# Transposes by DMA in place of TensorE, aggregated normalisation statistics and a new loop order in a Perceiver block

**Profile.** The page is one execution under the profiler, slowest core; times in us unless marked ns, Lnnn a source line. Parts: engine busy times, 40 slices in busy tenths (PEclk is TensorE's granted clock), DMA queues, the critical chain, the costliest instruction groups (busy, mean ns, idle before and its releaser), DMA issues.

```text
span 1620.9 us, 45468 instructions
## 1 busy us (share of the span) xinstructions
PE 1523.8 (94%) x16068; PEld 1318.5 (81%) x16068; DVE 1374.7 (85%) x2719; ACT 1195.2 (74%) x2684; POOL 703.5 (43%) x1134
## 2 busy tenths in 40 slices
PE   3889999999999999999999999999999999999843
PEld 2768788888988888888888888898888889888632
DVE  5768989898998989899898989889898989989564
ACT  4666677878777787878777787877778787877433
POOL 3224372734436272543636263453627354353320
PEclk9999999999999999999999999999999999999876
DMA  6221010101101010110102020110101011000000
GB/s 153 73 72 60 21 54 21 60 21 34 35 15 58 21 60 21 41 40 15 47 21 60 21 60 21 34 31 17 60 21 60 21 34 46 15 28 9 14 14 7
DMA packets 59696, 61.40 MB, mean 38 GB/s; under 512 B 5648, under 2 KB 56976, under 8 KB 59536
## 3 DMA queue, kind: packets, MB, share of 16 engines
q1 hardware_dynamic: 59536, 58.92, 12.5%
HBM read 50.51 MB, written 4.19 MB: 34 GB/s over the span
## 4 chain that ended last, share of the span: by engine, by line
PE 89%; DVE 5%; ACT 4%; POOL 2%; issue 1%; SPq 0%; DMA 0%; DVEq 0%; POOLq 0%; ACTq 0%
PE bank L911 53%; PE bank L981 7%; PE bank L956 7%; PE bank L1007 5%; PE bank L1079 3%; PE bank L1051 3%; PE bank L1097 2%; PE bank L1059 2%; PE bank L1086 2%; PE bank L1069 1%; PE bank L1040 1%; PE bank L1024 1%; PE bank L1092 1%; ACT E L617 1%; PE bank L934 0%
## 5 line engine op out<-in xcount | busy, mean ns | idle before, releaser
L503 POOL TENSOR_TENSOR E<-E,rden 128x512 f32<-128x512 f32 x256 | 265.8, 1041 | 560.5 <-DVE rden L717 560.3
L911 PE MATMUL bank<-pT_hi,c_hi 128*128 128x256 f16 x1024 | 279.7, 273 | 9.9 <-ACT E L617 8.2
L911 PE MATMUL bank<-c_hi,qp_hi 128*128 128x256 f16 x1024 | 281.2, 275 | 3.4 <-DVE qp_lo L696 3.2
L911 PE MATMUL bank<-c_lo,qp_hi 128*128 128x256 f16 x1024 | 281.2, 275 | 0.0
L911 PE MATMUL bank<-c_hi,qp_lo 128*128 128x256 f16 x1024 | 281.1, 275 | 0.0
L911 PE MATMUL bank<-pT_hi,c_lo 128*128 128x256 f16 x1024 | 279.4, 273 | 0.0
L911 PE MATMUL bank<-pT_lo,c_hi 128*128 128x256 f16 x1024 | 279.3, 273 | 0.0
L593 ACT ACTIVATE o_hi<-bank 128x512 f16<-128x512 f32 x256 | 153.4, 600 | 143.2 <-PE bank L911 141.1
L617 ACT ACTIVATE E<-bank,nmax 128x256 f32<-128x256 f32 x512 | 238.7, 481 | 15.7 <-DVE nmax L712 15.4
L590 ACT ACTIVATE pT_hi<-bank 128x512 f16<-128x512 f32 x256 | 152.9, 597 | 105.4 <-PE bank L981 105.3
L696 DVE TENSOR_TENSOR o_lo<-bank,o_hi 128x512 f16<-128x512 f32 x256 | 174.7, 687 | 36.5 <-ACT o_hi L593 33.5
(11 more groups left out here) (183 smaller groups left out, 4127.5 us busy)
## 6 DMA issues: line engine op xcount, KB each, us to landing
cst<-in_ctx_n SPq DMA_DIRECT2D x64, 256.0 KB, 2.8
cst<-in_ctx_t SPq DMA_DIRECT2D x64, 256.0 KB, 3.6
xin<-in_x SPq DMA_DIRECT2D x16, 256.0 KB, 3.4
x<-in_x SPq DMA_DIRECT2D x16, 256.0 KB, 3.2
kd<-k SPq DMA_DIRECT2D x128, 32.0 KB, 2.0
out_dram<-yo SPq DMA_DIRECT2D x16, 256.0 KB, 3.0
sT<-in_wq SPq DMA_DIRECT2D x4, 256.0 KB, 8.3
o_hi<-in_wkT SPq DMA_DIRECT2D x4, 256.0 KB, 5.9
```

The source lines that it names most:

```text
L503: pool.tensor_tensor(E[:, slot], E[:, slot], rden[:, slot, :].unsqueeze(2).broadcast_to([P, 2, NK]), ALU.mult).then_inc(scaled, 1)
L911: last = pe.matmul(o, a, b, start=(k == 0), stop=(k == n - 1))
```

**Starting point.**

- median of 3 runs: 1619.7 us (1619.23 to 1621.31)
- profiled execution, its own time: 1622.69 us
- its span in the profile: 1620.9 us
- mean granted TensorE clock: 0.975
- busy: PE, weight loads, DVE, ACT, POOL: 1523.8, 1318.5, 1374.7, 1195.2, 703.5 us
- chain of waits: share of PE: 89%
- bytes moved by DMA: 61.40 MB

**Task.**

```python
x = x + xattn(_layernorm(x), ctx)          # 16 heads of 64
x = x + attn(_layernorm(x))                # 16 heads of 16
x = x + ffn(_layernorm(x))                 # hidden size 1024

def xattn(x1, x2):
    q = x1 @ Wq
    k, v = jnp.split(x2 @ Wkv, 2, axis=-1)
    attn = softmax(einsum('bhid,bhjd->bhij', q, k) * 64 ** -0.5)
    return einsum('bhij,bhjd->bhid', attn, v) @ Wo + bo     # heads merged

def attn(x):
    q, k, v = x @ Wq.T, x @ Wk.T, x @ Wv.T                 # heads split
    a = softmax(einsum('bhqd,bhkd->bhqk', q, k) * 256 ** -0.5 * dist_w)
    o = einsum('bhqk,bhkd->bqhd', a, v)                    # heads merged
    return (o - mean(o)) * rsqrt(var(o) + 1e-5) * gamma + beta

def ffn(x):
    h = bit_linear(x, w1)                                  # act_quant, weight_quant
    h = silu(depthwise_conv1d(h, conv_w, conv_b))
    return bit_linear(h, w2)
```

**Modification.** Every T, A2, F2, lnT, AT and F5 (transposes on TensorE) goes, with the evictions of its PSUM bank. In their place the values are split into f16 halves in SBUF first, hi on ScalarE and lo on GpSimd, and one DMA transpose from the SyncE queue turns both halves at once: sixteen DT, three nD and two F5 of 256 KB and two AD of 512 KB in an iteration. E has four buffers instead of two, the split values have two and the transposed values four. Cross-attention's PV follows its S by more steps. The scaling on GpSimd is two tensor_scalar instead of one tensor_tensor. The mean and variance of a normalisation are joined by two bn_aggr on VectorE in place of nine small operations on GpSimd. ORDER is a new list; the tail's lists get the new events. Quantising the feed-forward weights moves behind F4 and F6 of iteration 1.

```diff
-E = sb("E", [P, 2, 2, NK], F32)
-pT_hi, pT_lo = sb("pT_hi", [P, 2, 2, QH * S], F16), sb("pT_lo", [P, 2, 2, QH * S], F16)
+E = sb("E", [P, NE, 2, 2, P], F32)                       # NE, NP, NT = 4, 2, 4
+prob = sb("prob", [P, NP, 2, 2, 2, P], F16)
+pT = sb("pT", [P, NT, 2, 2, QH * S], F16)
...
 # SyncE
+elif k == "DT":
+    sp.wait_ge(p_low, 16 * i + (e[1] + 1))
+    if it.key != 0 or e[1] >= NT:
+        sp.wait_ge(full, it.pv_full(e[1] - NT))
+    sp.dma_start_transpose(pT[:, e[1] % NT].rearrange("p h t (j q) -> p (h t j) q", j=2),
+                           prob[:, e[1] % NP].rearrange("p h t j k -> p (h t j k)")).then_inc(pT_in[e[1] % NT], 16)
+elif k == "F5":                                          # nb -> nT, 128x1024 bf16, two in an iteration
+elif k == "nD":                                          # halves -> turned[c], 128x1024 f16, c in "XAF"
+elif k == "AD":                                          # pa -> p2, 128x2048 f16, two in an iteration
...
 # GpSimd
 def inverse_root(c, n):
-    # nine small tensor_tensor on the halves' statistics, pow(-0.5), two more
+    pool.wait_ge(aggregated[c], n + 1)
+    pool.tensor_tensor(z["rstd"], z["mv"][:, :, 1], eps[:], ALU.add).then_inc(steps_of[c], 1)
+    pool.tensor_tensor(z["rstd"], z["rstd"], neghalf[:], ALU.pow).then_inc(steps_of[c], 1)
+    for t in range(2):
+        last = pool.tensor_scalar(z["nmr"][:, t:t + 1], z["mv"][:, t, 0:1], z["rstd"][:, t:t + 1], -1.0, ALU.mult, ALU.mult)
 def scale(idx, slot):
-    pool.tensor_tensor(E[:, slot], E[:, slot], rden[:, slot, :].unsqueeze(2).broadcast_to([P, 2, NK]), ALU.mult)
+    for j in range(2):
+        last = pool.tensor_scalar(E[:, slot, :, j, :], E[:, slot, :, j, :], rden[:, slot, j:j + 1], 1.0, ALU.mult, ALU.mult)
+elif k == "PL":
+    pool.wait_ge(p_high, 16 * i + (e[1] + 1))
+    pool.tensor_tensor(flat(prob[:, e[1] % NP, 1]), flat(E[:, e[1] % NE]), flat(prob[:, e[1] % NP, 0]), ALU.subtract)
+elif k == "nL":                                          # rows - halves hi, 128x512
+elif k == "AL":                                          # W - pa hi, 128x1024
...
 # ScalarE
-elif k == "T":
-    act.activation(pT_hi[:, e[1] % 2], two(bank[:]), ACT.Copy).then_inc(hi_ready, 1)
+elif k == "PH":
+    act.wait_ge(scaled, 16 * i + (e[1] + 1))
+    if it.key > 0 or e[1] >= NP:
+        act.wait_ge(*pT_landed(i, e[1] - NP))
+    act.activation(flat(prob[:, e[1] % NP, 0]), flat(E[:, e[1] % NE]), ACT.Copy).then_inc(p_high, 1)
 elif k == "EX":
+    if it.key > 0 or (it.key == 0 and e[1] >= NE):
+        act.wait_ge(p_low, 16 * i + (e[1] + 1 - NE))
...
 # VectorE
+def norm(c, n):
+    for t in range(2):
+        last = dve.bn_aggr(z["mv"][:, t, :], z["bn"][:, t, :])
-elif k == "T":
-    low(pT_lo[:, e[1] % 2], two(bank[:]), pT_hi[:, e[1] % 2]).then_inc(moved_d, 1)
...
 # TensorE
-elif k == "T":
-    pe.wait_ge(scaled, 16 * i + (s + 1))
-    for kt in range(2):
-        for j in range(2):
-            last = pe.transpose(bank[:, kt * 256 + j * P:kt * 256 + (j + 1) * P], E[:, s % 2, j, kt * P:(kt + 1) * P], ident[:])
 elif k == "PV":
-    whole(("T", s))
+    pe.wait_ge(*pT_landed(i, e[1]))
```

More of the change, by code:

```diff
@@ L108, with last_pv @@
 WEIGHTS = {
[1 row of a table removed]
+    (0, 0): [("WQ", 3), ("LW", 0)],
     (0, 2): [("W", 0), ("LW", 1)], (0, 6): [("W", 1), ("LW", 2)], (0, 10): [("W", 2), ("LW", 3)],
[2 rows of a table removed]
-}
-PROLOGUE = [("X1",), ("PAD",), ("WQ", 0), ("WK", 0), ("X1a",), ("lnT",), ("q", 0), ("C0", 0), ("WQ", 1), ("qp", 0, 0), ("qp", 0, 1),
-            ("q", 1), ("qp", 0, 2), ("qp", 0, 3), ("WK", 1), ("WQ", 2), ("S", 0), ("C0", 1), ("EX", 0), ("RC", 0),
-            ("C0", 2), ("qp", 1, 0), ("WK", 2), ("WK", 3)]
+    (1, 0): [("W", 3)],
+}
+QUANTIZE = {
+    ("F4", 1, 1): [("WS", 3), ("WT", 3), ("WU", 3), ("LW", 4), ("W", 4)],
+    ("F6",): [("WS", 4), ("WT", 4), ("WU", 4)],
+}
+PROLOGUE = [("X1",), ("LN", "X"), ("PAD",), ("WQ", 0), ("WK", 0), ("X1a",), ("nH", "X"), ("nL", "X"), ("nD", "X"), ("q", 0), ("C0", 0), ("WQ", 1), ("qp", 0, 0), ("qp", 0, 1),
+            ("q", 1), ("qp", 0, 2), ("qp", 0, 3), ("WK", 1), ("WQ", 2), ("S", 0), ("C0", 1), ("EX", 0), ("RC", 0),
+            ("C0", 2), ("qp", 1, 0), ("WK", 2), ("WK", 3), ("C0", 3)]
+STEP = ("S", "EX", "RC", "PH", "PL", "DT", "PV")
+def last_pv(c):
+    k = 4 * c + 3
+    return ("PV", k if ("PV", k) in ORDER else k - STEPS)
 def present(e, i):
@@ L123, in present @@
     k = e[0]
[L124 to L129, removed]
+    if k in STEP:
+        return 0 <= i + e[1] // STEPS < NG
     if k in ("qp", "q"):
         return cross and (e[1] < 4 or nxt)
+    if k in ("nH", "nL", "nD"):
+        return {"X": nxt, "A": prev, "F": ffn}[e[1]]
+    if k == "LN":
+        return {"X": nxt, "A": prev, "O": prev, "F": ffn}[e[1]]
     if k in ("lnT", "X0", "X1", "X1a", "LX"):
@@ L148, in events @@
             out.append(e)
-            if e[0] == "T":
+            if e[0] == "DT":
                 out += WEIGHTS.get((i, e[1]), [])
+        elif i == 1:
+            out += QUANTIZE.get(e, [])
     return out
@@ L188, in n_moved_a, with _after, after_in @@
 def n_moved_a(e):
-    return {"EX": 1, "F4b": 2, "F5": 1}.get(e[0], 0)
+    return {"EX": 1, "F4b": 2}.get(e[0], 0)
+def _after(l, e):
+    return sum(n_full(x) for x in l[l.index(e) + 1:])
+AFTER_F6 = {2: _after(LISTS[2], ("F6",)), NG - 1: _after(LISTS[2], ("F6",)),
+            NG: _after(LISTS[NG - 1], ("F6",)), NG + 1: _after(LISTS[NG], ("F6",))}
+def after_in(key, e):
+    l = LISTS[{2: 2, NG - 1: 2, NG: NG - 1, NG + 1: NG}[key]]
+    return sum(n_full(x) for x in l[l.index(e) + 1:])
+AFTER_F3 = {k: after_in(k, ("F3", 3)) for k in (2, NG - 1, NG, NG + 1)}
 class Iteration:
@@ L224, in thru, with pv_full @@
         return self.before(f, sum(f(x) for x in self.events[:n + 1]))
+    def pv_full(self, k):
+        if ("PV", k) in self.events:
+            return self.thru(n_full, ("PV", k))
+        return self.thru_last(n_full, ("PV", k + STEPS))
     def bank(self, e):
@@ L262, in bank_free @@
             found.setdefault(f, []).append(sum(f(y) for y in l[l.index(release_event(x)) + 1:]))
[L263 to L266, removed]
+    return [(f, it.before(f, -min(after))) for f, after in found.items()]
 def program(nc, x, ctx_n, ctx_t, wq, wkT, wv, wo, bo, w2q, w2k, w2v, gamma, beta, w1T, w2T, cw, cb, dist, out):
@@ L286, in program @@
         dw = sb("dw", [P, S], F32)
-        ident, identb = sb("ident", [P, P], F32), sb("identb", [P, P], BF16)
+        ident = sb("ident", [P, P], F32)
         magic = sb("magic", [P, 1], F32)
-        neg1, deps, fourd, neghalf = (sb(n, [P, 2], F32) for n in ("neg1", "deps", "fourd", "neghalf"))
-        wsum, wsc, winv = sb("wsum", [P, 2], F32), sb("wsc", [P, 2], F32), sb("winv", [P, 2], F32)
+        eps, neghalf = sb("eps", [P, 2], F32), sb("neghalf", [P, 2], F32)
+        wstat = sb("wstat", [P, 6], F32)
+        wsum, wsc, winv = wstat[:, 0:2], wstat[:, 2:4], wstat[:, 4:6]
         cst = sb("cst", [P, 2, 2, 2, 256], F32)
@@ L358, in program @@
         x_in, xn_done, xres_in, xres_b = sem("x_in"), sem("xn_done"), sem("xres_in"), sem("xres_biased")
-        max_done, exp_done, rden_done, scaled = sem("max_done"), sem("exp_done"), sem("rden_done"), sem("scaled")
+        max_done, rden_done, scaled = sem("max_done"), sem("rden_done"), sem("scaled")
+        p_high, p_low, pT_in = sem("p_high"), sem("p_low"), [sem(f"pT_in{n}") for n in range(NT)]
+        sp_passed, pool_passed = sem("sp_passed"), sem("pool_passed")
         st_ready = {c: sem(f"stats_ready{c}") for c in "XAOF"}
         rs_ready = {c: sem(f"norm_ready{c}") for c in "XAOF"}
+        aggregated = {c: sem(f"aggregated{c}") for c in "XAOF"}
         steps_of = {c: sem(f"steps{c}") for c in "XAOF"}
+        rows_hi, rows_lo, rows_in = ({c: sem(f"{n}{c}") for c in "XAF"} for n in ("rows_hi", "rows_lo", "rows_turned"))
         padded, an_done, x1_beta = sem("padded"), sem("an_done"), sem("x1_beta")
@@ L374, in program, with pT_landed, nth, rows_read @@
         two = lambda t: t.rearrange("p (k t) -> p k t", k=2)
+        def pT_landed(i, k):
+            return pT_in[k % NT], 16 * (STEPS // NT) * i + 16 * (k // NT + 1)
+        def nth(it, c):
+            return {"X": it.i + 1 if it.key >= 0 else 0, "A": it.i - 1, "F": it.i - 2}[c]
+        def rows_read(it, c):
+            before = {"F": (), "A": (("F", -1), ("X", 1)), "X": (("A", 0), ("X", 1)), "O": (("X", 2), ("A", 0))}[c]
+            return next((rows_lo[p], it.i + n) for p, n in before
+                        if p == "X" and c != "O" or ("nL", p) in it.events)
+        def halves_read(it, c):
+            p = {"F": "X", "A": "F", "X": "A"}[c]
+            if c == "F" and it.key >= NG:
+                p = "A"
+            elif ("nD", p) not in it.events and c != "F":
+                p = "X"
+            return rows_in[p], 16 * {"F": it.i + (1 if p == "X" else -1), "A": it.i - 1 if p == "F" else it.i + 1,
```

(184 more changed lines are left out.)

117 lines of the change are left out of this document (52 added, 65 removed), and 63 rows, old and new, of tables (LAST, ORDER, WEIGHTS).

**After the run.** The kernel now needs 7.9% less time.

The kernel now takes 1491.63 us (median of 4, 1489.69 to 1494.1); the kernel before took 1619.47 us beside it. The ratio is 0.9212, 95% interval 0.9194 to 0.9231: 128 us less, against a forecast of 1485 us and a range of 1435 to 1630. The profiled execution took 1489.69 us and its span is 1487.9.

What follows compares the result with a forecast made beforehand. TensorE was taken to bound the kernel where the change acts: 1619.7 less 16 x 10.9 us is 1445, and with stalls of about 20 to 40 and 15 for the tail it is 1485 us, range 1435 to 1630.

Steps and rivals of the forecast that it cites:

- TensorE bounds the kernel, and 10.9 us of it go in each iteration: Loop iteration: TensorE is busy all 92.99 us; removing transposes takes off 10.9 us and leaves 82.1.
- Three engines above 80% will cost 2 to 3 us an iteration in stalls: Loop: three engines above 80% and longer waits for each value cost an estimated 2 to 3 us an iteration.
- The serial chains of the last iterations add 15 us: Last iterations, where chains are serial: 15 us added, an estimate.
- The engines' loads after: ScalarE unchanged, VectorE about 70, GpSimd 65 us: Loop: ScalarE trades evictions for same-size copies, VectorE loses sixteen subtractions to some 70 us, GpSimd takes them, reaching 65.
- Transposes one at a time at 4 us would make it slower: Loop: 25 serial DMA transposes take 100 us against 93, kernel ends near 1730 us; chance of slower 0.18.

**Why the total was forecast well, and which of its steps missed.**

The main cause of the outcome is the TensorE time that the transposes took. In the loop TensorE was busy all of an iteration's 92.99 us before and is busy all of its 81.51 us now. With as many transposes put back on TensorE as discarded work, and everything else as changed, an iteration took 92.99 us again and the kernel 1660.75 us, 169 more than the changed one. That is 43 us more than the kernel before (39 between the profiles' spans): what the change adds at equal TensorE time, and by the stores it lies outside the loop. The gain of 128 us is what is left of the one after the other.

The forecast was 1485 us: 1445 with the removed TensorE time, some 25 of stalls and 15 for the end.

- *TensorE bounds the kernel, and 10.9 us of it go in each iteration.* Right: an iteration lost 11.48 us. Much of the difference stands in the chain of waits before: thirteen of the sixteen softmax transposes took 0.44 us, but three took 0.58 or 0.59, and with all pieces as they stand there the sum is 11.4.

```profile
840.05 0.59 PE bank L981 x4
...
844.23 0.59 PE bank L981 x4
...
914.07 0.58 PE bank L981 x4
```

- *Three engines above 80% will cost 2 to 3 us an iteration in stalls.* Wrong for the loop: TensorE waited for nothing in twelve iterations, with VectorE busy 72.1, ScalarE 71.2 and GpSimd 65.5 us of 81.51. Those shares, 80 to 88%, brought no stall here. By the forecast's own numbers GpSimd's 65 of 82.1 us were 79%. The sum was also off: 2 to 3 us over sixteen iterations are 32 to 48 us, not the 20 to 40 that it took, and would have given 1492 to 1508.
- *The serial chains of the last iterations add 15 us.* Too small, and only half of the place. At equal TensorE time the last part was 22.6 us longer and the start, which the sum did not name, 15.9. Issuing the nine transposes of the last two iterations twice cost 28.8 us more, 3.2 us each: there the time from issue to landing, 3.1 us or more, stands in the open, where TensorE and two evictions had done the work in place. How much of the 22.6 us is TensorE's lower granted clock there was not tried. At the start, one transpose of the first group stood behind the input loads in the same queue; done on TensorE instead, it gave back 11 of the 15.9 us. Where the other 5 go was not tried.
- The two misses nearly cancel, and that is luck: the sum allowed 20 to 40 us for stalls in the loop and 15 for the end, and what came is none in the loop and about 40 at the two ends. The total was near partly for a wrong reason.
- *The engines' loads after: ScalarE unchanged, VectorE about 70, GpSimd 65 us.* Measured 71.2 (73.7 before), 72.1 and 65.5. For GpSimd that is partly luck: a softmax split took 1.22 us and not 1.07, so sixteen of them 19.5 us and not 17, and the lighter statistics, which the forecast left out, made up for it. With the old statistics GpSimd was busy 69.4 us.
- *The statistics* had no term at all. Joined on GpSimd as before, with the rest changed, the kernel took 1514.12 us: 22 us of the gain hang on that small part. Before, TensorE waited for nothing in the loop and GpSimd was busy 43.5 of 92.99 us. With the splits moved to GpSimd and the old joining on it as well, it is busy 69.4 us of an iteration of 82.85, and TensorE waits about 1 us in an iteration for halves that come from GpSimd. So GpSimd at 65.5 us had little to spare, be it in busy time or in how late its values may come.
- *Transposes one at a time at 4 us would make it slower,* the forecast's main risk. They overlap: each lands after 3.1 us and the next can start after some 1.5. But the room is smaller than the DMA's busy share of 0.56 suggests. With 39 transposes in an iteration instead of 23 it took 86.49 us, with the 16 DMA engines busy 0.79 and the SyncE queue waiting for only 14 us of it, where it had waited for 32 of 81.51. That the queue sets the pace there is a reading of the trace; no run shows it.

That the new loop order was needed to keep TensorE busy behind the DMA was not tried; the run with TensorE's time put back shows only that the order gave nothing by itself.

**What to carry to other kernels.**

Where one engine is busy all the time in the loop, count what leaves it; then ask what each moved piece costs where nothing hides it, at the start and at the end. Here a transpose by DMA cost no time in the deep pipeline, where its queue had room, and nearly its whole landing in a serial chain. So the first group may keep the old way, which gave 13 us here; the same for the last groups was not tried. An engine that takes over the moved work can hold up the others while a sixth of its time is still idle, and small operations on it are then worth taking away.

**What the runs showed of the hardware.**

A DMA transpose of 256 KB from SBUF to SBUF lands after 3.1 us, like a plain load from HBM, but holds the issuing queue for 1.23 us where a plain load holds it about 0.4 in the loop.

VectorE's subtraction of a constant from 128x1024 values, f32 to bf16, is the same instruction before and after, with both tiles in SBUF; its mean went from 749 to 1210 ns, and its median from 690 to 920, as GpSimd's busy share went from 43 to 71%. From the groups by line and the view of that tile, first of the kernel before, then of the kernel after (in the view of the tile min/median/max in ns):

```profile
L846 DVE TENSOR_SCALAR nb<-nf 128x1024 bf16<-128x1024 f32 x32 | 24.0, 749 | 1.6 <-ACT nf L655 1.6
L846 DVE TENSOR_SCALAR nb<-nf x32: 682/690/1990, 284.5 to 1610.9; 128x1024 bf16<-128x1024 f32 x32
```

```profile
L966 DVE TENSOR_SCALAR nb<-nf 128x1024 bf16<-128x1024 f32 x32 | 38.7, 1210 | 4.3 <-DMA nT<-nb 3.9
L966 DVE TENSOR_SCALAR nb<-nf x32: 683/920/1752, 283.6 to 1476.4; 128x1024 bf16<-128x1024 f32 x32
```

Operations that read PSUM kept their times (the low half of the attention's output took 687 and 684 ns), and so did VectorE's maximum over 128x1024 values in SBUF (1220 ns in both). The Trainium skill, "SBUF — State Buffer", section SBUF: two separate sides, has a GpSimd operation and a VectorE operation that runs in a two-port mode or has two SBUF inputs take a shared pair of SBUF ports in turn, each for the whole instruction. The longer times of the subtraction agree with it; no run here showed the mode of an instruction or separated this from other causes.
